# x block 0, x block 1 and Wk loaded as f32 by SyncE and rounded by VectorE, one K group moved, final norm in two parts

### Which function is being tuned?

```python
qkv = x @ W_attn + b_attn                 # C = 1024, 16 heads of 64
att = q @ k.T * scale / temperature + slope * (pos_k - pos_q)   # causal
y = softmax(att) @ v
x = layernorm(x + y @ W_proj + b_proj)
h = silu(x @ w1.T * s1) * (x @ w2.T * s2)   # 4096 hidden
h = gelu(h @ h1.T * s)
h = gelu(h @ h2.T * s)
out = layernorm(x + h @ w3.T * s3)
```

### What was edited?

- SyncE loads block 0 (eight chunks), Wk (eight chunks) and block 1 (two halves) as f32 into space that V fills later; VectorE copies them to the bf16 tiles, and TensorE waits for these copies (`first_ok`).
- VectorE's memset of V_all comes behind the copies. SyncE's constants come behind Wk, the bias of V behind block 1, the masks and the identity last, with a semaphore of their own.
- GpSimd's queue begins with Wv, after the seventh pair of chunks has landed.
- The last of the late K groups moves to the first step of the second pass; the PT buffers take another order in memory.
- The norm of the last four row tiles is split into tiles 4 to 6 and tile 7.

```diff
@@ late
-        return 2 + 20 * g // 40
-    return min(NLATE, 24 + g - 41)
+        return 2 + 19 * g // 40
+    return min(NLATE, 23 + g - 41)
...
+    xs0 = at("xs0", 16 * KB, [128, 8, 512], F32)
+    xs1 = at("xs1", 32 * KB, [128, 8, 512], F32)
+    Wks = at("Wks", 48 * KB, [128, 8, C], F32)
...
-    PT = [at(f"PT{i}", (112 + i) * KB, [128, 512], BF16) for i in range(NPT)]
+    PT = [at(f"PT{i}", (112 + (0, 2, 4, 6, 1, 3, 5, 7)[i]) * KB, [128, 512], BF16)
+          for i in range(NPT)]
@@ pe
         for c in range(8):
-            e.wait_ge(wk_in[c], 32)
+            e.wait_ge(first_ok, 2 * c + 2)
...
-                    e.wait_ge(xb_in[j % 4], 16 * (j // 4 + (j % 4 > 0)))
+                    if j == 1:
+                        e.wait_ge(first_ok, 24)
+                    else:
+                        e.wait_ge(xb_in[j % 4], 16 * (j // 4 + (j % 4 > 1)))
...
+            if g == LAG:
+                late_group(NLATE - 1)
...
-                        e.wait_ge(const_in, 16 * 7)
+                        e.wait_ge(mask_in, 16 * 3)
@@ act
-        e.wait_ge(const_in, 16 * 7)
+        e.wait_ge(const_in, 16 * 4)
...
+            if g == LAG:
+                keep(NQKV - 1)
...
+                if p == 1 and nh == 1 and t == 6:
+                    root(4, 7, 7)
...
-        root(4, 8, 7)
+        root(7, 8, 8)
@@ dve
+        for c in range(8):
+            e.wait_ge(wk_in[c], 32)
+            e.tensor_copy(xb[0][:, c, :], xs0[:, c, :]).then_inc(first_ok, 1)
+            e.tensor_copy(Wk[:, c, :], Wks[:, c, :]).then_inc(first_ok, 1)
+        for c in range(8):
+            if c % 4 == 0:
+                e.wait_ge(xs1_in[c // 4], 16)
+            e.tensor_copy(xb[1][:, c, :], xs1[:, c, :]).then_inc(first_ok, 1)
+        e.wait_ge(first_ok, 24)
         e.memset(V_all[:, :, :, 64:96], 1.0).then_inc(dv, 1)
         n.up()
-        e.wait_ge(const_in, 16 * 7)
+        e.wait_ge(const_in, 16 * 4)
...
+                norm_stats(1, 4, 7, 31)
-        norm_stats(1, 4, 8, 32)
-        norm_scale(4, 8, 7)
-        norm_rows(range(4, 8))
+        norm_scale(4, 7, 7)
+        norm_rows((4,))
+        norm_stats(1, 7, 8, 32)
+        norm_rows((5,))
+        norm_scale(7, 8, 8)
+        norm_rows((6, 7))
@@ pool
-        for c in range(8):
-            e.dma_start(out=xb[0][:, c, :], in_=x_blk[0, c]).then_inc(wk_in[c], 16)
-            e.dma_start(out=Wk[:, c, :],
-                        in_=W_attn[128 * c:128 * c + 128, C:2 * C]).then_inc(wk_in[c], 16)
-
...
-        block(1)
+        e.wait_ge(wk_in[6], 32)
         weights(Wv, 2, wv_in)
@@ sp
+        for c in range(8):
+            e.dma_start(out=xs0[:, c, :], in_=x_blk[0, c]).then_inc(wk_in[c], 16)
+            e.dma_start(out=Wks[:, c, :],
+                        in_=W_attn[128 * c:128 * c + 128, C:2 * C]).then_inc(wk_in[c], 16)
...
+        for i in range(2):
+            e.dma_start(out=xs1[:, 4 * i:4 * i + 4, :],
+                        in_=x_blk[1, 4 * i:4 * i + 4].rearrange("c p m -> p c m")
+                        ).then_inc(xs1_in[i], 16)
...
+        e.dma_start(out=id_bf[:], in_=ident[:]).then_inc(mask_in, 16)
+        e.dma_start(out=m1_sb[:], in_=mask1_in[:]).then_inc(mask_in, 16)
+        e.dma_start(out=m2_sb[:], in_=mask2_in[:]).then_inc(mask_in, 16)
...
-            if g <= LAG:
+            if g <= LAG + 1:
```

More of the change, by code:

```diff
@@ L345, in _build @@
     wk_in = [sem(f"wk_in{c}") for c in range(8)]
+    xs1_in = [sem(f"xs1_in{i}") for i in range(2)]
+    first_ok = sem("first_ok")
+    mask_in = sem("mask_in")
     wv_in = sem("wv_in")
@@ L1452, in sp @@
         e.dma_start(out=bk_sb[:], in_=bqk_in[:, 1, :]).then_inc(const_in, 16)
-        e.dma_start(out=id_bf[:], in_=ident[:]).then_inc(const_in, 16)
-        e.dma_start(out=m1_sb[:], in_=mask1_in[:]).then_inc(const_in, 16)
-        e.dma_start(out=m2_sb[:], in_=mask2_in[:]).then_inc(const_in, 16)
+        for i in range(2):
+            e.dma_start(out=xs1[:, 4 * i:4 * i + 4, :],
+                        in_=x_blk[1, 4 * i:4 * i + 4].rearrange("c p m -> p c m")
+                        ).then_inc(xs1_in[i], 16)
         e.dma_start(out=bv_bc[:],
                     in_=b_attn[None, 2 * C:3 * C].broadcast_to([128, C])).then_inc(bv_in, 16)
+        e.dma_start(out=id_bf[:], in_=ident[:]).then_inc(mask_in, 16)
+        e.dma_start(out=m1_sb[:], in_=mask1_in[:]).then_inc(mask_in, 16)
+        e.dma_start(out=m2_sb[:], in_=mask2_in[:]).then_inc(mask_in, 16)
         e.wait_ge(srow_ok, 1)
```

### What did one profiled run look like?

The page is one execution under the profiler, slowest core; times in us unless marked ns, Lnnn a source line. Parts: engine busy times, 40 slices in busy tenths (PEclk is TensorE's granted clock), DMA queues, the critical chain, the costliest instruction groups (busy, mean ns, idle before and its releaser), DMA issues.

```text
span 3406.4 us, 49227 instructions; the slowest of 8 cores (3376.6 to 3406.4 us)
## 1 busy us (share of the span) xinstructions
PE 3332.9 (98%) x15952; PEld 1530.3 (45%) x15952; DVE 1655.4 (49%) x2412; ACT 1088.9 (32%) x1916; POOL 428.0 (13%) x674
## 2 busy tenths in 40 slices
PE   7999999999999999999999999999999999999998
PEld 3444444444444444444444444444444444444443
DVE  2226688888885544444443333135454444333313
ACT  1223677777778422111111111022211111111101
POOL 1000022221112311000000000111100000000010
PEclk9999799999999999999999999999999999999999
DMA  9532022211112854466676455955446566645492
GB/s 163 105 91 95 20 71 83 55 34 34 25 27 56 219 98 78 74 109 108 109 164 127 86 99 88 202 81 124 76 68 120 97 122 142 141 88 98 87 182 71
DMA packets 140798, 333.56 MB, mean 98 GB/s; under 512 B 14279, under 2 KB 68680, under 8 KB 136716
## 3 DMA queue, kind: packets, MB, share of 16 engines
q0 software_dynamic: 89120, 213.79, 39.0%
q1 hardware_dynamic: 51436, 116.62, 10.7%
HBM read 479.20 MB, written 56.62 MB: 157 GB/s over the span
## 4 chain that ended last, share of the span: by engine, by line
PE 92%; DMA 3%; DVE 2%; issue 1%; ACT 1%; POOL 0%; DVEq 0%; ACTq 0%; SPq 0%; POOLq 0%
PE ps L637 44%; PE ps L666 13%; PE ps L573 7%; PE ps L538 7%; PE ps L512 7%; PE ps L487 6%; PE ps L739 4%; PE ps L587 1%; DMA Tb<-T_scr 1%; PE ps L497 1%; DVE Mparts L989 1%; DMA xb<-x_blk 1%; PE ps L725 1%; ACT PT L786 1%; PE ps L746 1%
## 5 line engine op out<-in xcount | busy, mean ns | idle before, releaser
L637 PE MATMUL ps<-Tb,ring 128*128 128x512 bf16 x4096 | 910.9, 380 | 11.9 <-DMA Tb<-T_scr 8.3
L637 PEld LDWEIGHTS ps<-Tb,ring 128*128 128x128 bf16 x4096 | 401.7, 98 | 499.9 <-issue 20.8
L786 ACT ACTIVATE PT<-ps 128x512 bf16<-128x512 f32 (+1 forms) x1088 | 570.9, 584 | 163.4 <-PE ps L538 132.4
L989 DVE TENSOR_REDUCE Mparts<-ps 128x1 f32<-128x1024 f32 x384 | 460.4, 1220 | 77.8 <-PE ps L573 71.1
L666 PE MATMUL ps<-x2fm_p,ring 128*128 128x512 bf16 x2048 | 443.0, 379 | 0.0
L538 PE MATMUL ps<-Qh,Kh 68*128 68x512 bf16 (+7 forms) x1280 | 351.8, 349 | 9.9 <-ACT PT L786 7.0
L573 PE MATMUL ps<-Kh,Qh 68*128 68x512 bf16 (+1 forms) x1152 | 344.9, 376 | 7.2 <-DVE Mparts L989 6.5
L637 PE MATMUL ps<-Rb,ring 128*128 128x512 bf16 x1536 | 342.0, 379 | 0.0
L637 PE MATMUL ps<-Ra,ring 128*128 128x512 bf16 x1536 | 342.0, 379 | 0.0
L512 PE MATMUL ps<-PT,V_all 128*65 128x512 bf16 (+12 forms) x1280 | 331.6, 350 | 3.2 <-ACT yst L807 1.2
L1225 DVE TENSOR_TENSOR u_t<-ps,p_t 128x512 f32<-128x512 f32 x64 | 44.3, 692 | 571.0 <-ACT p_t L893 571.0
(11 more groups left out here) (156 smaller groups left out, 2637.6 us busy)
## 6 DMA issues: line engine op xcount, KB each, us to landing
ring<-h1q POOLq DMA_DIRECT2D x128, 512.0 KB, 7.9
ring<-h2q POOLq DMA_DIRECT2D x128, 512.0 KB, 6.4
ring<-w1q POOLq DMA_DIRECT2D x64, 256.0 KB, 4.3
ring<-w2q POOLq DMA_DIRECT2D x64, 256.0 KB, 5.1
ring<-w3T POOLq DMA_DIRECT2D x32, 512.0 KB, 14.1
T_scr<-tst SPq DMA_DIRECT2D x30, 512.0 KB, 9.3
Tb<-T_scr SPq DMA_DIRECT2D x8, 1920.0 KB, 22.3
K_scr<-kst SPq DMA_DIRECT2D x16, 512.0 KB, 3.4
```

Source lines behind the costliest of these rows:

```text
L637: mm = e.matmul(bank(b), w[:, c, :], xT[:, c, :], start=(first and c == 0), stop=(c == 15), skip_group_check=not first)
L786: e.activation(PT[ti % NPT][:, q0:512], bank(4 + ti % 3, off=q0, n=512 - q0), ACT.Exp).then_inc(pt_ok, 1)
L989: e.reduce_max(Mparts[:, j, chn:chn + 1], bank(2 * (g % 2), n=width), axis=AX.X).then_inc(p1_red, 1)
```

### How fast was the old version?

| what | value |
|---|---|
| time, median of 3 runs | 3402.0 us (3396.24 to 3462.57) |
| time of the profiled execution | 3408.03 us |
| its span (slowest core, core 3) | 3406.4 us |
| spans of the eight cores | 3376.6 to 3406.4 us |
| TensorE matmul busy | 3332.9 us (98%) |
| VectorE busy | 1655.4 us (49%) |
| ScalarE busy | 1088.9 us (32%) |
| GpSimd busy | 428.0 us (13%) |
| DMA queue of GpSimd | 213.79 MB written, 39.0% of 16 engines' span |
| DMA queue of SyncE and others | 116.62 MB, 10.7% |

### What was expected?

The prediction took the kernel to be bound by TensorE, which hardly waits after 39.83 us. Its sum, 8.5 - 1 + 0.5 - 0.5 = 7.5 us off 3402 us, left 3394.5 us; it said 3394 us, range 3385 to 3403 us.

### What happened to the run time?

Change in run time: -0.43%.

The kernel went from 3399.32 us (median of all runs, 3394.15 to 3644.45) to 3382.89 us (3381.94 to 3811.14). The ratio is 0.9957 with a 95% interval of 0.9943 to 0.9970, about 15 us less. In some executions of every kernel here a whole die ran at a lower clock for long stretches; they are left out of the ratios, run ranges and medians given from here on.

A forecast was written before the change was run, and what follows sets the result against it.

The forecast's parts named there:

- the forecast gain of 7.5 us: Whole kernel: start 8.5 us off, 1 us of waiting for Wv, joint 0.5 us off, tail plus 0.5 us.
- the premise that only stretches in which TensorE waits can pay: TensorE hardly ever waits after 39.83 us, so only start, joint of the score passes and tail can pay.
- One K group fills a step in which TensorE waits; 0.5 us at most.: Joint of the two score passes: the moved K group fills a waiting step, taking at most 0.5 us off.
- The f32 loads take 8.5 us off: Start: 8 MB on SyncE's queue without casting; second K groups begin near 31 us, 8.5 us off.
- 330 forecast: Start: estimated rate in GB/s of SyncE's f32 loads, 24 us from about 4 us, then some 3 us of casts.
- put at 276 GB/s: Start, before the change: the casting queue brings 0.75 MB steps (f32 in memory) every 2.72 us, about 276 GB/s.
- Wv (the weights of V), held back to about 22 us, just fits and costs 1 us of waiting.: Start: Wv, 4 MB beside the rest of block 1, is needed near 46 us; 1 us of waiting.
- The split norm costs 0.5 us.: Tail: a second set of small operations, about 1.5 us, while stores start earlier: plus 0.5 us.
- The way to a slower kernel, Wv 12 us late, 3407 us,: Start: Wv, sharing DMA with block 1 and bias, lands some 12 us late; with longer tail 3407 us; over 2% slower: 0.01.

### Why was the prediction wrong?

**What the measured gain is.** The main cause is TensorE's clock at the joint of the two score passes, the step at which the second pass (exp, and the product with V) sets in beside the first (the maxima). Before the change TensorE idled 1.12 us there; on some cores its granted clock then fell from 2.4 to 1.2 GHz and stayed down for 10 to 55 us, although the engine had work all the time. On the slowest core that cost 25.4 us (score passes of 901.9 instead of 876.5 us), and the time of the kernel is that of the slowest core. With the last K group (eight matmuls of the projections) moved into that step the gap is gone and no core falls. With this move alone the kernel took 0.9953 of the time before, and the whole change takes 0.9957; with everything but the move it took 1.0016, and the clock fell again on five of eight cores. Six useless matmuls in the gap, with nothing moved, gave 0.9966.

**The forecast was 3394 us, 3385 to 3403 us, and the time is 3382.9 us**, under the range. The direction was right by luck: the forecast gain of 7.5 us rested on the earlier loads, which cost time, and the gain came from a term that the sum held at 0.5 us. Behind both stands the premise that only stretches in which TensorE waits can pay; most of the gain lay in a stretch in which it was busy in all of the time, at half the clock.

- *"One K group fills a step in which TensorE waits; 0.5 us at most."* This is the step that failed. Even as waiting time it was too small: the longest of these waits before is 1.1 us, and on a core whose clock did not fall the passes became 1.0 us shorter (876.5 to 875.5 us). Above all the term left out what the wait set off, the lower clock behind it, about 15 us in a typical execution. The signs were on the page: the spans of the cores reached from 3376.6 to 3406.4 us, and in the line of the granted clock one slice, around 340 to 425 us, stood at 7 where its neighbours had 9.
- *The f32 loads take 8.5 us off, and the second eight K groups, those of x block 1, begin near 31 us.* The rate was right: 333 GB/s in the stretch from 10 to 20 us, with 330 forecast, and the first K groups ended 6 us earlier. But the second groups began at 39.8 us in the median of the cores, against 37.7 us before: the loads cost about 2 us. (The rate of GpSimd's casting queue before, put at 276 GB/s, is 289 GB/s: a step of 2.72 us brings 786 KB. The sum does not use it.)
- *Wv (the weights of V), held back to about 22 us, just fits and costs 1 us of waiting.* It started at 23.2 us and was not late: it landed 27.1 us on, at 50.3 us, 6 us ahead of its first use. What was late was the second half of block 1, because the packets of Wv, and of what follows it in GpSimd's queue, shared the DMA engines with it: with that queue held back until block 1 had landed, the second K groups began 5 us earlier (34.7 us) and the kernel took 0.9940 of the time before. The prediction saw the competition, and had the wrong party wait. The 34.7 us are still 3.7 us above the forecast 31 us; what holds back the rest was not tested. The Trainium skill, page "DMA: Bandwidth & Descriptors", section "Issuing engines are not separate DMA queues", states that transfers from different issuing engines run on the same 16 DMA engines and interleave; the trace agrees, with 8.2 to 9.9 us between the halves of block 1 beside Wv and 2.7 to 4.1 us without it.
- *The split norm costs 0.5 us.* It gave about 0.2 us, from the last matmul to the end (13.6 to 13.4 us in the median of the cores); nothing hangs on it.
- *The way to a slower kernel, Wv 12 us late, 3407 us,* did not come about: Wv landed before its use, and with the late K group back in its old place and the loads as changed, the kernel took 1.0016 of the time before, with an interval (0.9998 to 1.0033) that includes no change.

The gain of the move and the loss of the loads stand together in the trace of the changed kernel: the start cost 2 us on the median core and the score passes gave back 1 us, which is why the die medians hardly moved.

### What carries over to other kernels?

When the time is that of the slowest of several cores, compare the cores first: a core that stands out by 25 us on the same program has one stretch in which it differs, and the granted clock by stretch finds it. Read a busy share of 100% together with the instructions done in it. Where the granted clock can fall, as TensorE's did here, a wait is priced by its length only if the clock stays up behind it; the wait of 1.12 us at the joint of two stages was worth closing, even with work that nobody needs. And a transfer that is not urgent can take time from the last part of an urgent one: here it was better started when all of the urgent one had landed, not when most of it had.

### What did the runs show of the hardware?

- A single idle gap of 1.12 us, in a stretch where TensorE had otherwise been busy for over 90% of the time, was followed by a fall of the granted clock to 0.50 on 3 of 8 cores in one trace and on 5 of 8 in another; the other cores, with the same gap, kept the clock. With the gap closed or cut to 0.50 us it stayed up on all 30 cores that stood at full clock before the place, in four traces. Why some fall and others do not was not settled.
- Once down, the clock stayed down for 10.2 us on most of these cores, but for 30.7, 41.0 and 54.6 us on others, with TensorE busy throughout. What ends such a spell was not tested.
- A wait of 0.50 us in the same place was followed by no fall on any of eight cores. The Trainium skill, page "TensorE: Matmul & The Clock Gate", section "A second HAM failure mode: psum-queue depth-cycling", tells of a kernel in which small idles between groups of matmuls make the clock swing between its two levels; the trace agrees that idles this short can go with a fall, and differs in that a single gap, of 1.12 us, was enough here.
- In the longer wait in front of the second K groups after the change (12.9 us on the slowest core) the clock fell on all eight cores and was down for 13.7 us, part of it in the wait and part behind it; at the shorter wait of before (5.8 us on core 3) it was down for 3.4 to 6.8 us.
